# A recommendation tower: one more table gathered instead of looked up by a one-hot product, and the Gram products of the last two batch tiles placed earlier in the program

## What was changed

The table `tbl_12` (1250 rows, padded to 1280: ten chunks of 128) is gathered instead of looked up: 16 tables are gathered, ten looked up. The transposes of tiles 0 and 1 follow other look-ups. On TensorE, the transposes of tile 2 stand between the halves of the Gram of tile 1 and behind them, and the Gram of tile 2 stands whole ahead of the wide layer 1, where it was cut in four behind parts of it. The `keep_warm` matmuls (small products whose result nobody reads) go. The Gram of tile 3 stands ahead of the dense product and layer 1 of tile 2, with a part of that layer between its halves. Layer 2 of tile 2 is split around layer 1 of tile 3. ScalarE and VectorE move and split in the order that fits.

```diff
--- before.py
+++ after.py
@@ -112,7 +112,7 @@
 
 
 
-    AFTER_LOOKUP = (2, 3, 4, 5, 7, 8, 9, 10)
+    AFTER_LOOKUP = (1, 2, 4, 5, 6, 7, 8, 9)
     assert len(AFTER_LOOKUP) == 2 * NG and max(AFTER_LOOKUP) < NOH
 
     BLOCK = 4
@@ -527,39 +527,37 @@
             x_high(0)
             act.wait_ge(w1_loaded, 16)
             act.wait_ge(wd_ready, 1)
-            w1_high(0)
-            w1_high(1)
+            for o in range(OC1):
+                w1_high(o)
             move_gram(0)
             z_high(0)
+            move_group(2, 1)
             move_gram(1)
+            move_group(2, 3)
             z_high(1)
-            move_group(2, 1)
-            w1_high(2)
-            w1_high(3)
-            wide_relu1(0)
-            move_group(2, 3)
             act.wait_ge(w2_loaded, 16)
             copy(w2_hi, w2_sb[:]).then_inc(w2_hi_ready, 1)
+            move_gram(2)
+            wide_relu1(0)
             wide_relu1(1)
             wide_relu1(2)
-            move_gram(2)
             wide_relu1(3)
+            move_group(3, 1)
             x_high(WIDE)
             z_high(2)
+            move_group(3, 3)
             relu2(0)
-            move_group(3, 1)
             move_y(0)
+            move_gram(3)
+            z_high(3)
             move_raw1(2)
             relu1(2, (0, 1))
-            move_group(3, 3)
-            move_gram(3)
-            z_high(3)
             relu1(2, (3,))
+            move_raw1(3)
+            relu1(3, (0, 1))
             relu2(1)
-            move_raw1(3)
+            relu1(3, (3,))
             move_y(1)
-            relu1(3, (0, 1))
-            relu1(3, (3,))
             relu2(2)
             move_y(2)
 
@@ -662,34 +660,32 @@
             dve.tensor_tensor(w1_dense_sum, w1_dense[:, 0, :], w1_dense[:, 1, :], ALU.add).then_inc(wd_ready, 1)
             x_low(0)
             dve.wait_ge(vec_ready, 1)
-            w1_low(0)
-            w1_low(1)
+            for o in range(OC1):
+                w1_low(o)
             move_gram(0)
             z_low(0)
+            move_group(2, 0)
             move_gram(1)
+            move_group(2, 2)
             z_low(1)
-            move_group(2, 0)
-            w1_low(2)
-            wide_low1(0)
-            move_group(2, 2)
-            w1_low(3)
             dve.wait_ge(w2_hi_ready, 1)
             dve.tensor_tensor(w2_lo, w2_sb[:], w2_hi, ALU.subtract).then_inc(w2_lo_ready, 1)
+            move_gram(2)
+            wide_low1(0)
             wide_low1(1)
             wide_low1(2)
-            move_gram(2)
+            move_group(3, 0)
             wide_low1(3)
+            move_group(3, 2)
             x_low(WIDE)
             z_low(2)
             relu2(0)
-            move_group(3, 0)
-            move_group(3, 2)
+            move_gram(3)
+            z_low(3)
             move_raw1(2)
-            move_gram(3)
             relu1(2)
-            z_low(3)
+            move_raw1(3)
             relu2(1)
-            move_raw1(3)
             relu1(3)
             relu2(2)
 
@@ -787,14 +783,12 @@
                 half_product(t, 0, CHUNKS, True, False)
                 half_product(t, 1, CHUNKS, True, False)
 
-            def layer1(t, h):
+            def layer1(t, h, chunks):
                 pe.wait_ge(z_lo, t + 1)
-                for c in range(CHUNKS):
-                    if h == 1 and c == CHUNKS // 2:
-
-                        layer1_transposes(t, 0)
+                for c in chunks:
                     last = half_product(t, h, c, False, c == CHUNKS - 1)
-                last.then_inc(raw1_done, 1)
+                if c == CHUNKS - 1:
+                    last.then_inc(raw1_done, 1)
 
             def layer1_transposes(t, h):
                 pe.wait_ge(raw1_dve if h else raw1_act, t - WIDE_TILES + 1)
@@ -835,26 +829,25 @@
                 if c == CHUNKS - 1:
                     last.then_inc(wide1_done, 1)
 
-            def wide_layer2():
+            def wide_layer2(ks):
                 pe.wait_ge(w2_lo_ready, 1)
 
-                for ks in (range(OC1 - 1), (OC1 - 1,)):
-                    for o in range(OC2):
-                        cols = slice(o * P, (o + 1) * P)
-
-                        pe.wait_ge(wide1_relu, OC1 - 1 + o)
-                        for k in ks:
-                            pe.wait_ge(wide1_lo, k + 1)
-                            last = parts_product(wide_ps(o), w2_hi[:, k, cols], w2_lo[:, k, cols],
-                                                 h1_hi[:, k, :], h1_lo[:, k, :], k == 0, k == OC1 - 1)
-                        if k == OC1 - 1:
-                            last.then_inc(l2_done, 1)
+                for o in range(OC2):
+                    cols = slice(o * P, (o + 1) * P)
+
+                    pe.wait_ge(wide1_relu, OC1 - 1 + o)
+                    for k in ks:
+                        pe.wait_ge(wide1_lo, k + 1)
+                        last = parts_product(wide_ps(o), w2_hi[:, k, cols], w2_lo[:, k, cols],
+                                             h1_hi[:, k, :], h1_lo[:, k, :], k == 0, k == OC1 - 1)
+                    if k == OC1 - 1:
+                        last.then_inc(l2_done, 1)
 
             def layer2_product(t, o, k):
                 return pe.matmul(l2_ps(t - WIDE_TILES + 1, o), w2_sb[:, k, o * P:(o + 1) * P], h1[:, t % 2, k, :],
                                  start=k == 0, stop=k == OC1 - 1)
 
-            def layer2(t):
+            def layer2_first(t):
                 r = t - WIDE_TILES + 1
                 if r >= 2:
 
@@ -868,9 +861,9 @@
                 for o in range(OC2):
                     for k in range(HALF1):
                         layer2_product(t, o, k)
-                    if o == 0 and t == TILES - 1:
-
-                        layer1_transposes(t, 1)
+
+            def layer2_last(t):
+                r = t - WIDE_TILES + 1
                 for o in range(OC2):
                     pe.wait_ge(h1_dve, r)
                     layer2_product(t, o, 2)
@@ -930,56 +923,57 @@
             half_of_chunks = CHUNKS // 2
             features_ready(0)
             gram(0)
+            transposes(2, 0)
             features_ready(1)
-            gram(1)
-            transposes(2, 0)
+            gram(1, 0, 2)
             transposes(2, 1)
             wide_dense(0)
+            gram(1, 1, 2)
+            transposes(2, 2)
             wide_dense(1)
-            pe.wait_ge(z_lo, 1)
-            keep_warm(20)
-            pe.wait_ge(z_act, 2)
-            keep_warm(10)
+            transposes(2, 3)
+            features_ready(2)
+            gram(2)
             pe.wait_ge(z_lo, WIDE_TILES)
             wide_layer1(0, range(CHUNKS))
-            transposes(2, 2)
             wide_layer1(1, range(CHUNKS))
-            transposes(2, 3)
             wide_dense(2)
-            wide_layer1(2, range(half_of_chunks))
-            features_ready(2)
-            gram(2, 0, 4)
-            wide_layer1(2, range(half_of_chunks, CHUNKS))
-            gram(2, 1, 4)
+            wide_layer1(2, range(CHUNKS))
             wide_dense(3)
-            wide_layer1(3, range(half_of_chunks))
-            gram(2, 2, 4)
-            wide_layer1(3, range(half_of_chunks, CHUNKS))
-            gram(2, 3, 4)
+            wide_layer1(3, range(CHUNKS))
             transposes(3, 0)
-            wide_layer2()
             transposes(3, 1)
-            layer1_dense(2)
+            wide_layer2(range(OC1 - 1))
             transposes(3, 2)
-            layer3(0)
-            layer1(2, 0)
-            layer1(2, 1)
+            wide_layer2((OC1 - 1,))
             transposes(3, 3)
             features_ready(3)
-            gram(3)
+            gram(3, 0, 2)
+            layer1_dense(2)
+            layer3(0)
+            layer1(2, 0, range(half_of_chunks))
+            gram(3, 1, 2)
+            layer1(2, 0, range(half_of_chunks, CHUNKS))
+            layer1(2, 1, range(CHUNKS))
+            layer1_dense(3)
+            layer1(3, 0, range(half_of_chunks))
+            layer1_transposes(2, 0)
             layer1_transposes(2, 1)
-            layer1_dense(3)
-            layer2(2)
-            keep_warm(15)
-            layer1(3, 0)
+            layer1(3, 0, range(half_of_chunks, CHUNKS))
+            layer1(3, 1, range(half_of_chunks))
+            layer2_first(2)
+            layer1(3, 1, range(half_of_chunks, CHUNKS))
+            layer2_last(2)
+            layer1_transposes(3, 0)
+            layer1_transposes(3, 1)
             layer3(1)
-            layer1(3, 1)
-            layer2(3)
+            layer2_first(3)
+            layer2_last(3)
             layer3(2)
 
 
-NGATHER = 15
-_ORDER = [3, 4, 7, 9, 10, 11, 13, 16, 17, 0, 1, 2, 5, 6, 8, 18, 20, 21, 22, 23, 25, 12, 14, 15, 19, 24]
+NGATHER = 16
+_ORDER = [3, 4, 7, 9, 10, 11, 13, 16, 17, 0, 1, 2, 5, 6, 8, 12, 18, 20, 21, 22, 23, 25, 14, 15, 19, 24]
 _TABLES = [f"tbl_{k}" for k in _ORDER]
 _PADDED = _TABLES[NGATHER:]
 _INS = ["r_dense_features", "ids", *_TABLES, "W_top1", "b_top1", "W_top2", "b_top2", "W_top3"]
```

## The computation

```python
def reference(r_dense_features, ids, tbl_0, ..., tbl_25, W_top1, b_top1, W_top2, b_top2, W_top3):
    # B = 512 samples, D = 128; tables of 1000, 1250, 12500 or 125000 rows
    e = jnp.stack([tbl_0[ids[:, 0]], ..., tbl_25[ids[:, 25]]], axis=1)       # 512 x 26 x 128
    combined = jnp.concatenate([x[:, None, :], e], axis=1)                   # 512 x 27 x 128
    interactions = jnp.einsum('bfd,bgd->bfg', combined, combined)
    iu, ju = jnp.triu_indices(27, k=1)
    z = jnp.concatenate([x, interactions[:, iu, ju]], axis=1)                # 128 + 351
    h = jnp.concatenate([z, x], axis=1)
    h = jnp.maximum(h @ W_top1 + b_top1, 0.0)                                # 607 -> 512
    h = jnp.maximum(h @ W_top2 + b_top2, 0.0)                                # 512 -> 256
    return h @ W_top3                                                        # 256 -> 1
```

## Baseline

| | |
|---|---|
| time, median of 3 runs | 131.51 us (130.94 to 135.08) |
| profiled execution: time, span | 133.21 us, 131.4 us |
| mean granted TensorE clock | 0.948 |
| PE busy / DVE / ACT / POOL | 112.8 / 78.5 / 77.1 / 65.3 us |
| indirect gathers | 60; median from issue to landing 3.3 us |
| chain of waits, share of PE | 75% |
| "issue" on that chain | 8% |

### Its profile

One profiled execution on the slowest core, in us unless ns is written; L12 is line 12 of the kernel. 1 busy time (PEld: TensorE's weight loads), 2 busy tenths in 40 slices (PEclk: granted clock), 3 DMA queues, 4 the chain that ended last, 5 costly groups with the idle time before them and its releaser, 6 DMA issues.

```text
span 131.4 us, 3774 instructions
## 1 busy us (share of the span) xinstructions
PE 112.8 (86%) x1645; PEld 96.2 (73%) x1645; DVE 78.5 (60%) x132; ACT 77.1 (59%) x139; POOL 65.3 (50%) x70
## 2 busy tenths in 40 slices
PE   4799969999999999997656799999938995578993
PEld 4677847878787788885545699998927795578881
DVE  1398458999989988990666278551378210283021
ACT  4763999998896596353656288262395131283131
POOL 3878878877878878777787878800000000000000
PEclk9999999999999999999995559999999999779999
DMA  3998898677546712112211212100000000000000
GB/s 95 276 301 299 278 400 320 248 236 209 177 159 211 251 46 52 47 40 60 64 44 47 64 46 59 41 25 0 5 0 0 5 0 5 5 0 0 5 0 1
DMA packets 5698, 13.54 MB, mean 103 GB/s; under 512 B 1769, under 2 KB 2801, under 8 KB 5554
## 3 DMA queue, kind: packets, MB, share of 16 engines
q1 hardware_dynamic: 3762, 9.37, 21.4%
q0 software_dynamic: 1920, 3.94, 10.7%
HBM read 13.30 MB, written 0.00 MB: 101 GB/s over the span
## 4 chain that ended last, share of the span: by engine, by line
PE 75%; ACT 9%; issue 8%; DVE 4%; DMA 2%; SPq 0%; ACTq 0%
PE ps L719 17%; PE ps L721 16%; PE ps L758 10%; PE ps L765 7%; PE ps L735 6%; PE ps L767 5%; PE ps L766 5%; ACT et L412 3%; DVE z L569 2%; PE ps L914 2%; ACT z L412 2%; DMA table_sb<-in_tbl 2%; PE ps L854 2%; PE ps L890 2%; ACT offset L434 2%
## 5 line engine op out<-in xcount | busy, mean ns | idle before, releaser
L357 POOL DMA_INDIRECT rows<-in_tbl,ids_sb x60 | 64.3, 1072 | 19.3 <-issue 17.7
L719 PE MATMUL ps<-one_hot_mem,hi_mem 128*128 128x512 f32 x98 | 40.5, 414 | 2.2 <-DVE one_hot_mem L590 2.2
L721 PE MATMUL ps<-one_hot_mem,lo_mem 128*128 128x512 f32 x98 | 39.4, 402 | 0.0
L590 DVE TENSOR_SCALAR one_hot_mem<-offset 128x1024 fp32r<-128x1024 f16 x49 | 33.7, 738 | 6.3 <-ACT offset L434 4.5
L412 ACT ACTIVATE et<-ps 128x512 f32<-128x512 f32 (+2 forms) x27 | 21.9, 907 | 13.7 <-PE ps L721 10.5
L719 PEld LDWEIGHTS ps<-one_hot_mem,hi_mem 128*128 128x128 f32 x98 | 19.2, 196 | 6.5 <-issue 2.6
L721 PEld LDWEIGHTS ps<-one_hot_mem,lo_mem 128*128 128x128 f32 x98 | 19.2, 196 | 3.8
L412 ACT ACTIVATE z<-ps 32x192 f32<-32x192 f32 (+1 forms) x40 | 12.1, 302 | 15.8 <-PE ps L758 11.6
L569 DVE COPY z<-ps 32x192 f32<-32x192 f32 (+1 forms) x40 | 12.9, 322 | 13.7 <-PE ps L758 10.3
L758 PE MATMUL ps<-et 128*32 128x26 f32 x1024 | 13.5, 204 | 8.6 <-issue 7.6
L758 PEld LDWEIGHTS ps<-et 128*32 128x32 f32 x1024 | 11.8, 121 | 10.6 <-issue 8.8
(11 more groups left out here) (62 smaller groups left out, 124.6 us busy)
## 6 DMA issues: line engine op xcount, KB each, us to landing
table_sb<-in_tbl SPq DMA_DIRECT2D x5, 640.0 KB, 4.0
table_sb<-in_tbl SPq DMA_DIRECT2D x5, 512.0 KB, 5.0
w_sb<-in_w_laid SPq DMA_DIRECT2D x1, 1536.0 KB, 8.8
rows<-in_tbl,ids_sb POOLq DMA_INDIRECT x60, 3.3
table_sb<-in_tbl SPq DMA_DIRECT2D x2, 256.0 KB, 3.3
h_mem<-in_W_top SPq DMA_DIRECT2D x2, 256.0 KB, 4.8
w_sb<-in_W_top SPq DMA_DIRECT2D x1, 512.0 KB, 5.4
x_sb<-in_r_dense_features SPq DMA_DIRECT2D x1, 256.0 KB, 6.0
```

The source lines that it names most:

```text
L357: pool.indirect_dma_start(rows[:, t % 2, GATHERED.index(k), :], None, tables[k], bass.IndirectOffsetOnAxis(ids_sb[:, t, k:k + 1], 0),).the ...
L590: dve.tensor_scalar(one_hot[:, m % OH_RING:m % OH_RING + 2, :], offset16[:, n % 2, :, :], float(c), None, ALU.is_equal).then_inc(one_hot_r ...
L719: pe.matmul(sum_bank(n), table_hi[0:TP, n % 3, c, :], one_hot[0:TP, m % OH_RING, :], start=c == 0, stop=False)
L721: last = pe.matmul(sum_bank(n), table_lo[0:TP, n % 3, c, :], one_hot[0:TP, m % OH_RING, :], start=False, stop=c == TC[n] - 1)
```

## Timing with the edit

Change in run time: -4.9%.

| | before | after |
|---|---|---|
| time, median of 4 runs each | 132.76 us (130.94 to 135.08) | 125.30 us (124.23 to 125.95) |
| ratio | | 0.951, 95% interval 0.940 to 0.963 |
| profiled execution: time, span | 133.21, 131.4 us | 124.80, 123.0 us |
| mean granted TensorE clock | 0.948 | 0.972 |
| TensorE idle ahead of Gram products, "issue" | 7.6 us | 5.5 us |

The change makes the kernel 4.9% faster.

What follows compares the result with a forecast made beforehand. TensorE was taken to bound the kernel. Layer 1 of tile 3 ending near 113.5, a 5.2 us tail and 1.5 for tile 2's layers were put at 120.5; some 2 us for starved Grams made 122.5 us, range 119.5 to 127.

Steps and rivals of the forecast that it cites:

- Look-ups forecast 4.5 us shorter: Look-ups: a table of ten chunks at 0.45 us each goes, so they end about 4.5 us earlier, near 57.
- the four more gathers no hindrance to tiles 0 and 1: Look-ups: the rows of tiles 0 and 1 land well before their transposes, despite four more gathers.
- Wide layer 1 forecast to start at 78: Gap behind the Gram of tile 1: wide layer 1 starts at 78 instead of 80.3, ending 10 us on, at 88.
- the 73 of the forecast: Gap ahead of wide layer 1: the last gather of tile 2 still lands near 73 us.
- Gram 3 forecast to start at 94.5: Gram of tile 3: waits for the last of 64 gathers, landing at 93, and starts at 94.5 instead of 109.0.
- Gram 3 forecast to end at 101.5: Gram of tile 3: ends near 101.5, with half a product of tile 2 inside.
- tile 3's layer 1 to start at 107: Behind the Gram of tile 3: move and split, 5.7 us, let layer 1 start at 107, behind tile 2's.
- Layer 1 of tile 3 forecast to end at 113.5: Layer 1 of tile 3: with 4.3 us of products and 2 us of tile 2's layer 2, ends near 113.5.
- 2 us added for Grams that starve for instructions: End of the sum: some 2 us for starved Grams raise 120.5 to 122.5 us.
- The terms, 113.5, 5.2 and 1.5: Tail: layer 1 of tile 3 ends at 113.5; move to end takes 5.2 us; tile 2's layers 2 and 3 add 1.5.
- The way in which the change was to fail: Wide layer 1: without idle products the clock stays at half, 10 us more, 132 us; chance of slower 0.02.

Runs made afterwards that it cites:

- the tables alone: The kernel before with 16 tables gathered and ten looked up, old order and idle products kept: 131.20 us, ratio to before 0.983.

## Looking back

### Why the prediction was right, and where its steps missed

The main cause of the outcome is that Gram 3 (the Gram products of tile 3, the last ones) and the move of its products, the last long stretch on which the end hangs, start 12.3 us earlier (the move at 101.93 instead of 114.22), while 8.4 us of that reach the end of the span. Two things bring it about, and a third keeps part of it. Ten chunks of look-up less let the first Gram start 4.4 us earlier; alone this made the kernel 1.7% faster. The new order puts Gram 2 into the gap ahead of wide layer 1 and Gram 3 ahead of layer 1 of tile 2; alone, with the stops of TensorE moved out of Gram 3, it made it 2.9% faster, and 0.983 times 0.971 is nearly the 0.951 of both. (As it stands, with a stop of 2.33 us at the end of Gram 3 in the profiled run, the new order with the old tables took 129.78 us in its fastest run and 132.51 to 135.10 in the other three, against 133.92 of the kernel before.) Putting only Gram 3 back behind layer 1 of tile 2 gave 132.61 us against 125.30 (4.7 us slower by the ratios to the kernel before, 7.3 by the medians), putting only Gram 2 back 128.31 (1.7 and 3.0). What keeps part of the gain is the place of TensorE's stops, idle times that come once in 128 records of short products: in the changed kernel none falls into Gram 3. When 24 small records ahead of it brought one to the end of Gram 3, without delaying its start, 1.9 us of span were lost.

- Look-ups forecast 4.5 us shorter, and the four more gathers no hindrance to tiles 0 and 1: right. Gram 0 started 4.4 us earlier, with no wait for a gather.
- Wide layer 1 forecast to start at 78, behind the last gather of tile 2 and a Gram with a stop in it, and to end at 88: missed by 2.1 and 2.8 us. The last rows of tile 2 were there at 72.0, 1 us before the 73 of the forecast, so the gather was not what held Gram 2. It started only at 74.35, since ScalarE copied these rows (73.28 to 74.00) behind the move of Gram 1 (70.03 to 73.26), a wait that the forecast does not have; and a stop of 2.19 us inside it drew it out to 80.2. The first eleven products then ran at half clock, 0.21 us each instead of 0.12, which is 1.0 us.
- Gram 3 forecast to start at 94.5 because of the last gather: the time was near, the reason wrong. It started at 96.26, and its transposes (94.85) waited for no gather: TensorE's own program, late from wide layer 1, brought it there. The last gather was issued at 89.30, as the forecast had it (89.5).
- Gram 3 forecast to end at 101.5, tile 3's layer 1 to start at 107: near, 101.9 and 107.9. The last 0.6 us are VectorE, which moved tile 2's sums (107.37 to 107.79) only behind the split of tile 3.
- Layer 1 of tile 3 forecast to end at 113.5 and the span at 120.5, with 2 us added for Grams that starve for instructions: 115.5 and 123.0 measured. (The terms, 113.5, 5.2 and 1.5, make 120.2.) That 2 us was about the right size is luck. Gram 3, for which they were meant, had no stop at all and took 5.7 us, where 7 were forecast. The loss was elsewhere: Gram 3 started 1.8 us late, and layer 1 of tile 3 took 7.6 us instead of 6.5, as 5.0 us of products (42) stood there instead of 4.3, and with them transposes and a wait of 0.81 us for the ReLU, which the sum leaves out.
- 122.5 us against 125.3 measured: the sum was one of the span, which came out at 123.0. The time of the profiled execution is 1.8 us above its span, before as after, and the sum left that out. The range of 119.5 to 127 took it in.
- The way in which the change was to fail, half clock all through wide layer 1 for want of the idle products (10 us more): the half clock is there, but ended by 82.6 us and cost 1 us. The clock stood at 0.50 from 80.0 to 82.6, behind a Gram with a stop of 2.19 us in it, and at 1.00 from there to 90.8, with products on end throughout. (78 products stand in wide layer 1, not 84.)

The clock has a part as well. With the tables alone, 3.0 of the 4.6 us were given back behind the look-ups, 1.5 of them in the tail, where TensorE worked on at 1.2 GHz after a wait. The changed kernel has such a wait too (2.58 us, 105.3 to 107.9). In the profiled run the clock held at 1.00; of its four timed runs two had a mean clock of 0.972 and took 124.8 and 124.2 us, two had 0.945 and took 126.0 and 125.8. In two other kernels the same wait was followed by 0.52 (with Gram 2 put back) and 0.56 (the new order with the old tables), and by 1.00 in that last kernel with 106 small records added. Why it holds in one run and not in the other stays open, and up to 1.5 us of a difference between two traces here can be this.

### What to carry to other kernels

When two changes seem to bring more together than each alone, first look for a stop or a fallen clock that sits on the chain in one arrangement and beside it in another, and run each kernel more often: here the parts added up in the end (1.7% and 2.9% to 4.9%). Cut a long row of very short matmuls so that each 128 records hold some longer products, and count where the stops fall after each change to the program, even one far ahead. What is put into a gap ahead of a wait is worth what it takes out of the stretch behind, not the shortening of the gap, which here did not shorten at all.

### What the runs showed of the hardware

TensorE stops at fixed places of its instruction stream. In 512 short matmul records on end they cut the row into 189, 128, 128 and 67, with 1.3 to 1.9 us idle at each cut; in Gram 3 a stop took 2.33 us before, 1.91 with the tables alone, 2.59 with Gram 3 put later, and none was seen where 19 longer products stood between two halves and the place fell early in the second half. Gram 2 of the kernel before, in quarters of 64 records with 9 to 12 products of 0.12 us between them, has none either:

```profile
86.92 0.75 PE L758 MATMUL ps<-et 128*32 128x26 f32 x64
...
88.87 0.75 PE L758 MATMUL ps<-et 128*32 128x26 f32 x64
```

That the place is one of the instruction stream is shown by moving it: 24 records more ahead of Gram 3 put a stop of 1.67 us at record 123 of its second half, and 106 records more took one of 2.33 us away from the last record. That the engine waits there for its instructions is the reading that fits; no trace shows the fetch itself. The section "Instruction fetch mechanics" of the page "Runtime: NRT & Kernel Launch" of the Trainium skill calls the crossing of a block mostly hidden. In these runs it is hidden among products of 256 columns, and not in rows of Gram products, where a stop took up to 2.59 us; the measurement decides.

The records label such a stop "issue", but not every "issue" is one: the 2.58 us ahead of the first product of tile 3 in the changed kernel end 0.1 us after VectorE's move of tile 2's sums (107.79), for which that product waits.

```profile
107.37 0.42 DVE L567 COPY table_sb<-ps 128x256 f32<-128x256 f32 x1
```

```profile
107.90 0.36 PE L761 MATMUL ps<-lo_mem,one_hot_mem 128*128 128x256 f32 x1 [2.58 <-issue]
```
